# Two 64-row heads in one column block of the stack, the row maximum carried in the stack, and one set of bias blocks for both score products

## The chip, the cores and the metric

The kernel runs on one core of one Trainium2 chip. The metric is the device time of one execution in microseconds, taken as the median of the runs.

## The reference, cut to what matters

It is a two-layer decoder over 16 sequences of 128 tokens, 128 channels, 16 heads of 8 channels. Each of the six sublayers adds its result to `x` and normalises. Three of them are multi-head attentions, and only these are touched:

```
energy = einsum('bhqd,bhkd->bhqk', q, k) + bias          # layer 0, self: bias_table[rel(q - k)]
att    = softmax(energy / (sqrt(128) * temp))            # layer 1, self: causal mask, scale 8 ** -0.5
out    = einsum('bhqk,bhkd->bhqd', att, v) @ W           # layer 1, cross: int mask, scale 8 ** -0.5
```

The others are a single-head cross attention (layer 0), a mixture of 16 experts run four times (layer 0) and a ternary feed-forward with a convolution (layer 1).

## The kernel before

**Stages.** All five engines run one program in the order: loads and constants, attention 0 (16 sequences), the single-head cross attention, the expert stage, attentions 1 and 2 (32 sequences in one pipeline), the last feed-forward. Every engine's queue is written out by hand; semaphores tie them together.

**Chunks.** Four sequences make a chunk of 512 tokens (`CT`); there are 12 chunks. `build_*` projects q, k and v of the next chunk; q and k are split into three bf16 parts (`qkp`; ACT makes part 0, DVE the rest, POOL parts 1 and 2 in `attn_pool`). `attn_sp.restack` stores the parts to DRAM (`parts_q`, `parts_k`) and reads them back into `stack` in `big`: for each head a block of 6 x 8 = 48 rows (six products of parts stand for one product in float32), above it 80 rows of zeros. `stack` is double buffered by chunk (`p`) and holds 16 heads x 512 columns for each of q and k. As `big` also holds the expert weights, its zeros are written by engines: at the start by POOL and ACT, after the expert stage by ACT and DVE (semaphores `zeroed_0`, `zeroed_1`).

**One sequence.** Plain scores (`scores`, bank 0, queries on partitions) are made only for the row maximum, which DVE reduces (`maximum`). DVE splits it into two bf16 terms (`nparts`), PE turns that (the transpose of line 531) and DVE copies the turned block to `mt_sb`. Turned scores (`scores_t`, bank 1, keys on partitions) get the bias or mask, the stack product, and the maximum by one more matmul a head (`m_rows` as stationary, `mt_sb` as moving, line 479). ACT takes the exponential of 1024 columns at a time (`exp_of`, line 557), PE multiplies by `vpad` (which carries a column of ones for the denominator; line 542, output in 32-partition strips), ACT copies that to `osb`, PE turns it, DVE divides, PE turns again and projects, DVE adds to `x`. Both score products come in two halves of eight heads, one bank pair each.

**The pipeline.** In step t the queues hold the scores of sequence t, the turned scores and exponentials of t-1, the value product of t-2, the turn of t-3 and the projection of t-4, with parts of the next chunk's `build` between.

**Bias in attention 0.** `bias_sb` holds two sets of blocks (`w` = 0 for plain, 1 for turned scores), made from two selector tables by PE, stored to DRAM as rows, loaded as blocks into `big` (five DMAs of 512 KB) and copied into place by ACT and DVE.

Of the kernel before, what the change touches and what calls it, by code (L numbers as in the profile page):

```python
# [15 lines left out]
H = 16  # L16
# [17 lines left out]
TERMS = 6  # L34
Q_TERMS = (0, 0, 0, 1, 1, 2)
K_TERMS = (0, 1, 2, 0, 1, 0)


def decoder(nc, a, out):
    ctx = ExitStack()  # L40
    with ctx:
# [11 lines left out]
        bias_dram = nc.dram_tensor("bias_rows", [2, 3, 2 * P, H], BF16)  # L53
# [5 lines left out]
        stack = big[:, :].bitcast(BF16).rearrange("p (c w h t) -> p c w h t", c=2, w=2, h=H)  # L59
# [4 lines left out]
        bias_sb = scratch_b[:, :].bitcast(BF16).rearrange("p (w n h k) -> p w n h k", w=2, n=3, k=P)  # L64
        bias_raw = big[:, 8192:14336].bitcast(BF16).rearrange("p (w n k h) -> p w n h k", w=2, n=3, k=P)
# [22 lines left out]
        m_rows = sb("m_rows", [P, H, P], BF16)  # L88
# [51 lines left out]
        zeroed_0 = sem("zeroed_0")  # L140
        zeroed_1 = sem("zeroed_1")
# [17 lines left out]
        s_free = sem("scores_free")  # L159
        nm_ready = sem("nmax_ready")  # L160
# [87 lines left out]

        def four(ap):
            return ap.rearrange("p (b d) -> p b d", b=4)  # L250
# [44 lines left out]

        def attn_sp(sp, first, last):
# [10 lines left out]
            def restack(n):  # L307
                p = n % 2
                if n >= 2:
                    sp.wait_ge(stacked[p], 192 * (n // 2))  # L310
                for w in range(2):
                    sp.wait_ge(parts_made[p], 2 * (n // 2) + w + 1)
                    sp.dma_start(parts_dram[p][w].ap().rearrange("n d t -> d n t"), qkp[:, p, w, :, :]).then_inc(
                        parts_stored[p][w], 16)
                if n in (0, 1, NCH, NCH + 1):
# [114 lines left out]
        def attn_pe(pe, first, last, beside=lambda step: None):  # L430
# [3 lines left out]
            def scores(g, half):  # L434
# [4 lines left out]
                for b in range(2):  # L439
                    dst = bank[0][:, 512 * b:512 * b + 512]  # L440
                    if s == 0:
                        for n in range(2):
                            m0 = 8 * half + 4 * b
                            pe.matmul(heads(dst), anti_b[:, :], bias_sb[:, 0, n, m0:m0 + 4, :], start=(n == 0),  # L444
                                      stop=False, skip_group_check=True)
# [4 lines left out]
                    for k in range(4):  # L450
                        h = 8 * half + 4 * b + k
                        mm = pe.matmul(dst[:, P * k:P * k + P], stack[:, p, 0, h, P * j:P * j + P],  # L452
                                       stack[:, p, 1, h, P * j:P * j + P], start=False, stop=(k == 3),
                                       skip_group_check=True)
                mm.then_inc(s_ready, 1)

            def scores_t(g, half):
# [4 lines left out]
                for b in range(2):  # L462
                    dst = bank[1][:, 512 * b:512 * b + 512]
                    m0 = 8 * half + 4 * b
                    if s == 0:
                        for n in range(3):
                            pe.matmul(heads(dst), anti_b[:, :], bias_sb[:, 1, n, m0:m0 + 4, :], start=(n == 0),  # L467
# [6 lines left out]
                    for k in range(4):  # L474
                        h = m0 + k
# [8 lines left out]
            for t in range(g0, g1 + 4):  # L484
                if t < g1:
                    if t % CB == 0:
                        n = t // CB
                        pe.wait_ge(stacked[n % 2], 192 * (n // 2) + 192)
# [1276 lines left out]
```

## Time and profile before

| what | value |
|---|---|
| median of 3 runs | 1113.5 us (1111.39 to 1115.6) |
| profiled execution, time | 1113.04 us |
| profiled execution, span | 1111.3 us |
| PE busy / PEld / DVE / ACT / POOL | 82% / 67% / 44% / 48% / 27% |
| mean granted TensorE clock | 0.943 of full speed |
| chain that ended last, by engine | PE 53%, POOL 11%, DVE 10%, DMA 9%, ACT 7%, issue 7% |

A row begins with the start and the length of the operation or window. Times in the rows are microseconds from the span's start. PE is the matmul side of TensorE, PEld its weight loads, SPq and POOLq the queues that issue DMAs. The first score product of attention 0 starts at 44.33, of attentions 1 and 2 at 757.35; the value products of attention 0 end before 207.5, those of the last attention before 1016.

### The profile page before, as it was taken

To read this page: it belongs to the slowest core of one execution; us is meant where nothing else is said; L and a number is where in the kernel's file an instruction comes from. 1 tells how busy PE (TensorE), PEld (TensorE's weight loads), DVE (VectorE), ACT (ScalarE), POOL (GpSimd) and SP (SyncE) were. 2 spreads that over 40 slices of the span, in tenths; PEclk is the share of its full clock that TensorE was granted. 3 is DMA by queue.
4 is the path that set the end of the run, shared out by engine and by line. 5 is a ranking of instruction groups with operands and counts; after the bars stand their busy time and mean duration, and the time that the engine had idled before them with its cause. 6 is when DMAs were issued, how large, how long until landed. Compare 5 with 4: busy or idle time off the path is not lost.

```text
span 1111.3 us, 24690 instructions
## 1 busy us (share of the span) xinstructions
PE 914.1 (82%) x8826; PEld 741.5 (67%) x8826; DVE 487.1 (44%) x1331; ACT 530.0 (48%) x959; POOL 299.7 (27%) x347
## 2 busy tenths in 40 slices
PE   3399999686089989889889999946899999998892
PEld 2166666444089888889888989934677767775452
DVE  4345555344313232223323232334666666674475
ACT  1433334232147666566656666742444434354552
POOL 7011210214402222222222323441422213311123
PEclk9999999897589999999999999977999999999996
DMA  5633030049022222222222223252222333200000
GB/s 151 155 97 91 21 91 2 1 123 325 18 77 85 75 75 75 76 75 82 68 83 68 87 72 87 79 135 76 65 70 82 96 97 94 75 16 2 1 10 29
DMA packets 106119, 85.78 MB, mean 77 GB/s; under 512 B 10513, under 2 KB 96273, under 8 KB 106001
## 3 DMA queue, kind: packets, MB, share of 16 engines
q1 hardware_dynamic: 101584, 74.71, 23.5%
q0 software_dynamic: 4416, 9.45, 2.8%
q8 instruction: 81, 1.33, 0.5%
q14 instruction: 38, 0.30, 0.1%
HBM read 53.28 MB, written 29.80 MB: 75 GB/s over the span
## 4 chain that ended last, share of the span: by engine, by line
PE 53%; POOL 11%; DVE 10%; DMA 9%; ACT 7%; issue 7%; SPq 1%; ACTq 0%; POOLq 0%; DVEq 0%
PE bank L1358 7%; PE bank L1348 7%; PE bank L542 4%; POOL slots_x L1167 4%; POOL scratch_b L1175 4%; PE bank L467 3%; PE bank L479 3%; PE bank L476 3%; PE bank L452 3%; PE bank L444 3%; DMA rest<-slots_x 2%; PE bank L472 2%; PE bank L1490 2%; PE bank L448 2%; ACT scratch_e L557 2%
## 5 line engine op out<-in xcount | busy, mean ns | idle before, releaser
L1358 PE MATMUL bank<-big,qkp 128*128 x1472 | 199.5, 279 | 6.8 <-ACT qkp L1380 5.9
L1348 PE MATMUL bank<-qkp 128*128 128x128 f32 x1472 | 200.6, 280 | 4.9 <-ACT qkp L1374 3.4
L557 ACT ACTIVATE scratch_e<-bank,score_scale 128x1024 f32<-128x1024 f32 x96 | 106.9, 1113 | 192.9 <-PE bank L479 192.9
L1348 PEld LDWEIGHTS bank<-qkp 128*128 128x128 f32 x1472 | 183.3, 196 | 8.7 <-ACT qkp L1374 5.0
L1358 PEld LDWEIGHTS bank<-big,qkp 128*128 128x128 f32 x1472 | 182.1, 195 | 9.7 <-issue 9.6
L616 DVE TENSOR_REDUCE nmax<-bank 128x8 f32<-128x1024 f32 x96 | 117.4, 1223 | 120.1 <-PE bank L452 119.7
L1397 DVE COPY qkp<-bank 128x128 f32<-128x128 f32 x184 | 53.3, 291 | 252.8 <-PE bank L1339 216.2
L1374 ACT COPY qkp<-big 128x512 f32 x184 | 113.7, 618 | 88.5 <-issue 56.0
L1380 ACT ACTIVATE qkp<-bank 128x512 f32<-128x512 f32 x184 | 109.0, 592 | 47.2 <-PE bank L1348 39.2
L601 POOL TENSOR_TENSOR lnv<-lnv,neg_half 128x4 f32<-128x4 f32 (+1 forms) x22 | 24.3, 1103 | 364.8 <-DVE lnv L594 364.8
L1167 POOL DMA_INDIRECT slots_x<-scratch_b,small x64 | 61.9, 967 | 173.0 <-DVE small L1300 155.7
L476 PE MATMUL bank<-big 128*128 128x128 bf16 x768 | 107.5, 221 | 0.0
L479 PE MATMUL bank<-mt_sb,m_rows 128*128 128x128 bf16 x768 | 107.4, 221 | 0.0
L1175 POOL DMA_INDIRECT scratch_b<-slots_y,small x64 | 62.0, 968 | 116.7 <-DMA slots_y<-scratch_b 57.6
L479 PEld LDWEIGHTS bank<-mt_sb,m_rows 128*128 128x128 bf16 x768 | 75.7, 99 | 23.2 <-issue 0.8
L1339 PE MATMUL bank<-ident,rest 128*128 128x128 f32 x184 | 51.6, 282 | 39.8 <-DMA rest<-slots_x 39.7
L452 PEld LDWEIGHTS bank<-big 128*128 128x128 bf16 x768 | 61.3, 101 | 33.1 <-issue 4.6
L476 PEld LDWEIGHTS bank<-big 128*128 128x128 bf16 x768 | 75.8, 99 | 7.6
L606 POOL TENSOR_SCALAR x_all<-x_all,lnv 128x128 f32<-128x128 f32 x96 | 76.8, 811 | 2.3
L452 PE MATMUL bank<-big 128*128 128x128 bf16 x768 | 77.2, 225 | 0.0
L444 PE MATMUL bank<-scratch_b,anti_b 128*128 128x512 bf16 x128 | 40.1, 396 | 26.0 <-DMA big<-parts_k 24.6
L1339 PEld LDWEIGHTS bank<-ident,rest 128*128 128x128 f32 x184 | 27.8, 152 | 41.3 <-issue 41.3
(245 smaller groups left out, 1381.2 us busy)
## 6 DMA issues: line engine op xcount, KB each, us to landing
rest<-slots_x SPq DMA_DIRECT2D x40, 256.0 KB, 2.7
big<-parts_q SPq DMA_DIRECT2D x72, 128.0 KB
big<-parts_k SPq DMA_DIRECT2D x72, 128.0 KB
slots_y<-scratch_b SPq DMA_DIRECT2D x20, 256.0 KB
slots_y<-chunks SPq DMA_DIRECT2D x20, 256.0 KB
parts_q<-qkp SPq DMA_DIRECT2D x12, 384.0 KB, 2.5
parts_k<-qkp SPq DMA_DIRECT2D x12, 384.0 KB, 2.6
big<-in_L_ffn_W SPq DMA_DIRECT2D x1, 4096.0 KB, 20.1
```

What stands on the lines that cost most here:

```text
L452: mm = pe.matmul(dst[:, P * k:P * k + P], stack[:, p, 0, h, P * j:P * j + P], stack[:, p, 1, h, P * j:P * j + P], start=False, stop=(k == ...
L476: pe.matmul(dst[:, P * k:P * k + P], stack[:, p, 1, h, P * j:P * j + P], stack[:, p, 0, h, P * j:P * j + P], start=False, stop=False, skip ...
L479: mm = pe.matmul(dst[:, P * k:P * k + P], m_rows[:, h, :], mt_sb[:, g % 2, :], start=False, stop=(k == 3), skip_group_check=True)
L557: act.activation(probs[g % 2][:, 1024 * half:1024 * half + 1024], bank[1][:, :], ACT.Exp, scale=score_scale[:, s:s + 1]).then_inc(exp_done, 1)
L616: dve.tensor_reduce(nmax[:, 8 * half:8 * half + 8], heads(bank[0][:, :]), AX.X, ALU.max, negate=True).then_inc(s_free, 1)
L1167: pool.indirect_dma_start(out=slots_x[s % 2], out_offset=bass.IndirectOffsetOnAxis(ap=posi[s % 2][:, t:t + 1], axis=0), in_=tok_x[:, t, :] ...
L1175: pool.indirect_dma_start(out=tok_y[h][:, t, :], out_offset=None, in_=slots_y[h], in_offset=bass.IndirectOffsetOnAxis(ap=posi[h][:, t:t + ...
L1339: pe.transpose(pb(j % 2)[:, 0:P], xs_sb[j // GRP % 2][:, D * (j % GRP):D * (j % GRP) + D], ident[:, :]).then_inc(xsT_ready, 1)
L1348: mm = pe.matmul(pb(2 + j % 2)[:, P * c:P * c + P], w1_block[j % 2][:, P * c:P * c + P], xsT_sb[j % 2], start=True, stop=True, skip_group_ ...
L1358: mm = pe.matmul(pb(6 + j % 2)[:, 0:D], hT_sb[j % 2][:, P * c:P * c + P], w2_sb[:, bass.ds(e + P * c, D)], start=(c == 0), stop=(c == FC - 1))
L1374: act.copy(w1_block[j % 2], w1_sb[:, bass.ds(e, FF)]).then_inc(w1_copied, 1)
L1380: act.activation(hT_sb[j % 2], pb(2 + j % 2), ACT.Silu).then_inc(h_made, 1)
```

## The change

**Stack.** Each head now has 64 rows (`ROWS`): eight rows per channel, six of them products of parts, rows 6 and 7 of each eight are holes. Head 2i lies in rows 0 to 63 and head 2i+1 in rows 64 to 127 of column block i, so the stack takes 8192 of the 16384 columns of `big`. The two heads go to different banks (b = 0, 1), and the matmuls alternate between them.

**Maximum.** On the k side the holes of one channel hold ones (placed by DMA for the first two chunks of each pipeline, after zeros from a DRAM row `zero_rows`). On the q side they are zeroed by two more DMAs in each restack, and for each sequence two small DMAs on ACT's queue put the turned maximum there, after the plain scores. The matmuls with `m_rows` are gone, and so are `m_rows`, the engine-written zeros and `zeroed_*`. ACT, not DVE, copies the turned maximum from PSUM.

**Bias.** One set of blocks (three DMAs of 512 KB). For turned scores it is the moving operand as before, for plain scores the stationary one, against `anti_b`, in sixteen matmuls of 128 columns a half in place of four of 512.

**Order.** The value product moves from the end of a step to before the second half of the scores; both halves of the turned scores move back.

```
-TERMS = 6
+TERMS = 8
+ROWS = TERMS * HD
+FIRST_MAX = len(Q_TERMS)
+PIECES = 2 * len(Q_TERMS) + TERMS - FIRST_MAX
-        stack = big[:, :].bitcast(BF16).rearrange("p (c w h t) -> p c w h t", c=2, w=2, h=H)
+        stack = big[:, 0:8192].bitcast(BF16).rearrange("p (c w h t) -> p c w h t", c=2, w=2, h=H // 2)
...
+                if n == NCH:
+                    sp.wait_ge(w1_copied, NB * SECTIONS)
                 if n in (0, 1, NCH, NCH + 1):
-                    sp.wait_ge((zeroed_0, zeroed_1)[p], 1 if n < NCH else 3)
+                    for r in range(FIRST_MAX, TERMS):
+                        sp.dma_start(stack[r:P:TERMS, p, 1, :, :], zero_rows(TERMS * 2)).then_inc(holes_cleared[p], 16)
+                    sp.wait_ge(holes_cleared[p], 16 * 2 * (1 + n // NCH))
+                    for b in range(2):
+                        r0 = ROWS * b + FIRST_MAX
+                        sp.dma_start(stack[r0:r0 + 2, p, 1, :, :], ones_dram.ap()[0:64, :]).then_inc(ones_placed[p], 16)
...
+                for r in range(FIRST_MAX, TERMS):
+                    sp.dma_start(stack[r:P:TERMS, p, 0, :, :], zero_rows(TERMS * 2)).then_inc(stacked[p], 16)
...
-                        sp.dma_start(stack[r:TERMS * HD:TERMS, p, w, :, :],
-                                     parts_dram[p][w].ap()[part].rearrange("(h d) t -> d h t", h=H)).then_inc(
+                        sp.dma_start(stack[r:P:TERMS, p, w, :, :],
+                                     parts_dram[p][w].ap()[part].rearrange("(i e) t -> e i t", i=H // 2)).then_inc(
...
-                        for n in range(2):
-                            m0 = 8 * half + 4 * b
-                            pe.matmul(heads(dst), anti_b[:, :], bias_sb[:, 0, n, m0:m0 + 4, :], start=(n == 0),
-                                      stop=False, skip_group_check=True)
+                        for k in range(4):
+                            for n in range(2):
+                                pe.matmul(dst[:, P * k:P * k + P], bias_sb[:, n, 8 * half + 2 * k + b, :], anti_b[:, :],
+                                          start=(k == 0 and n == 0), stop=False, skip_group_check=True)
...
-                        pe.matmul(dst[:, P * k:P * k + P], stack[:, p, 1, h, P * j:P * j + P],
-                                  stack[:, p, 0, h, P * j:P * j + P], start=False, stop=False,
-                                  skip_group_check=True)
-                        mm = pe.matmul(dst[:, P * k:P * k + P], m_rows[:, h, :], mt_sb[:, g % 2, :], start=False,
-                                       stop=(k == 3), skip_group_check=True)
+                for k in range(4):
+                    for b in range(2):
+                        r0, i = ROWS * b, 4 * half + k
+                        c0 = 512 * b + P * k
+                        mm = pe.matmul(bank[1][:, c0:c0 + P], stack[r0:r0 + ROWS, p, 1, i, P * j:P * j + P],
+                                       stack[r0:r0 + ROWS, p, 0, i, P * j:P * j + P], start=False, stop=(k == 3),
+                                       skip_group_check=True)
...
+                if t < g1:
+                    act.wait_ge(mt_ready, t + 1)
+                    if t >= 2:
+                        act.wait_ge(m_placed, 32 * (t - 1))
+                    act.copy(mt_sb[0:2 * H, t % 2, :], pb(7).bitcast(BF16)[0:2 * H, 0:P]).then_inc(mt_free, 1)
+                    act.wait_ge(mt_free, t + 1)
+                    for b in range(2):
+                        r0 = ROWS * b + FIRST_MAX
+                        act.dma_start(stack[r0:r0 + 2, t // CB % 2, 0, :, P * (t % CB):P * (t % CB) + P],
+                                      mt_sb[H * b:H * b + H, t % 2, :]).then_inc(m_placed, 16)
+                if g0 <= t - 1 < g1:
+                    exp_of(t - 1, 1)
```

PE, one step of attention 1 without a build, before: from the transposed `onorm` (line 504) to the next step's first scores. The second halves of scores and turned scores come first here, the value product last.

```order
L504 MATMUL bank3<-ident,onorm 128x128 [waits z_made,mt_free,onorm_ready]
L448 MATMUL bank0<-causal_b,ident_b 128x512 [waits scores_free]
L452 MATMUL bank0<-big 128x128 x4
L472 MATMUL bank1<-ident_b,causal_b 128x512 [waits exp_done]
L476 MATMUL bank1<-big 128x128
L479 MATMUL bank1<-mt_sb,m_rows 128x128
L513 MATMUL bank3<-wt,oh 128x128 [waits oh_made]
L522 MATMUL bank2<-ident,osb0 128x128 [waits onorm_ready,o_copied]
L531 MATMUL bank3<-ident_b,nparts 128x128 [waits z_made,nmax_ready]
L542 MATMUL bank2<-scratch_e,vpad 32x128 [waits build_free,o_copied,exp_done]
L448 MATMUL bank0<-causal_b,ident_b 128x512 [waits scores_free,stacked1]
```

The same engine in a step of attention 1 of the changed kernel, from the same transpose on (lines 477 and 502 are the stack products, 536 the value product, 569 the turn of the maximum).

```order
L525 MATMUL bank3<-ident,onorm 128x128 [waits z_made,mt_free,onorm_ready]
L536 MATMUL bank2<-scratch_e,vpad 32x128 [waits build_free,o_copied,exp_done]
L471 MATMUL bank0<-causal_b,ident_b 128x512 [waits scores_free]
L477 MATMUL bank0<-big 128x128 x8
L496 MATMUL bank1<-ident_b,causal_b 128x512 [waits exp_done,m_placed]
L502 MATMUL bank1<-big 128x128 x8
L551 MATMUL bank3<-wt,oh 128x128 [waits oh_made]
L560 MATMUL bank2<-ident,osb0 128x128 [waits onorm_ready,o_copied]
L569 MATMUL bank3<-ident_b,nparts 128x128 [waits z_made,nmax_ready]
L496 MATMUL bank1<-ident_b,causal_b 128x512 [waits exp_done]
```

The value product now stands before the second half of the scores, the first half of the turned scores after it, and the second half of the turned scores behind the turn of the next maximum.

ACT, one step of attention 1 before: two exponentials, the copy of `oh` between them, the copy of `osb` last.

```order
L557 ACTIVATE scratch_e<-bank1,score_scale 128x1024 [waits av_done,scores_t_ready]
L569 COPY oh<-bank3 128x128 [waits proj_ready,oh_ready]
L557 ACTIVATE scratch_e<-bank1,score_scale 128x1024 [waits av_done,scores_t_ready]
L578 COPY osb1<-bank2 128x512 [waits o_turned,av_done]
```

ACT in a step of the changed kernel (line 583 is the exponential, 608 the copy of the turned maximum, 612 the two DMAs that place it).

```order
L594 COPY oh<-bank3 128x128 [waits proj_ready,oh_ready]
L600 COPY osb0<-bank2 128x512 [waits o_turned,av_done]
L583 ACTIVATE scratch_e<-bank1,score_scale 128x2x4x128 [waits av_done,scores_t_ready]
L608 COPY mt_sb<-bank3 32x128 [waits m_placed,mt_ready]
L612 DMA big<-mt_sb 2x8x128 [waits mt_free]
L612 DMA big<-mt_sb 2x8x128
L583 ACTIVATE scratch_e<-bank1,score_scale 128x2x4x128 [waits av_done,scores_t_ready]
```

Between the two exponentials stand now the copy and both DMA issues, and the second exponential is the last of the step.

## Rows read from the trace of the kernel before

**Rows 1.** Windows (busy: PE, PEld, DVE, ACT, POOL; clock; DMA share; GB/s): two chunks.

```profile
98.30:138.40 40.10, 39.23 (x448) 26.83 (x446) 21.29 (x50) 13.19 (x18) 8.98 (x12) 1.00 0.23 67
...
803.70:835.30 31.60, 30.23 (x421) 23.20 (x425) 21.84 (x50) 13.67 (x19) 7.69 (x9) 1.00 0.28 80
```

**Rows 2.** Timeline of PE, attention 1, a step without a build: start, us, operation.

```profile
842.16 0.22 PE L531 MATMUL bank<-ident_b,nparts 128*128 128x128 bf16 x1
...
842.31 1.08 PE L542 MATMUL bank<-scratch_e,vpad 128*32 128x128 f32 x32
...
843.32 0.39 PE L448 MATMUL bank<-causal_b,ident_b 128*128 128x512 bf16 x1
...
844.21 0.38 PE L472 MATMUL bank<-ident_b,causal_b 128*128 128x512 bf16 x1
...
844.43 0.22 PE L476 MATMUL bank<-big 128*128 128x128 bf16 x1
...
844.48 0.22 PE L479 MATMUL bank<-mt_sb,m_rows 128*128 128x128 bf16 x1
...
848.52 0.60 PE L522 MATMUL bank<-ident,osb 128*128 128x128 f32 x4
...
849.16 0.22 PE L531 MATMUL bank<-ident_b,nparts 128*128 128x128 bf16 x1
```

**Rows 3.** Timeline, same step: what DVE and ACT do between PE's work.

```profile
840.12 1.23 DVE L616 TENSOR_REDUCE nmax<-bank 128x8 f32<-128x1024 f32 x1 [0.30 <-PE bank L452]
...
842.88 0.21 DVE L655 COPY mt_sb<-bank 128x128 bf16<-128x128 bf16 x1
...
844.41 1.23 DVE L616 TENSOR_REDUCE nmax<-bank 128x8 f32<-128x1024 f32 x1 [1.32 <-PE bank L452]
...
845.48 0.22 PE L479 MATMUL bank<-mt_sb,m_rows 128*128 128x128 bf16 x1
...
845.74 1.11 ACT L557 ACTIVATE scratch_e<-bank,score_scale 128x1024 f32<-128x1024 f32 x1 [1.69 <-PE bank L479]
...
846.91 0.39 PE L472 MATMUL bank<-ident_b,causal_b 128*128 128x512 bf16 x1 [0.16 <-ACT scratch_e L557]
```

**Rows 4.** Timeline of PE, attention 0, a step without a build.

```profile
110.21 1.08 PE L542 MATMUL bank<-scratch_e,vpad 128*32 128x128 f32 x32
...
111.22 0.61 PE L444 MATMUL bank<-scratch_b,anti_b 128*128 128x512 bf16 x2
...
112.54 0.81 PE L467 MATMUL bank<-scratch_b,anti_b 128*128 128x512 bf16 x3
...
119.41 1.08 PE L542 MATMUL bank<-scratch_e,vpad 128*32 128x128 f32 x32
```

**Rows 5.** SP's issues in the timeline: a small load; six pieces of the stack.

```profile
4.50 0.43 SPq L678 DMA_DIRECT2D abias<-in_L_attn_bq  x1
...
803.67 4.17 SPq L323 DMA_DIRECT2D big<-parts_q  x6
```

**Rows 6.** DMA issues: count, KB each, median us to landing; the last from 736 to 760.

```profile
abias<-in_L_attn_bq SPq DMA_DIRECT2D x1, 0.5 KB, 2.3
...
chunks<-in_x_T SPq DMA_DIRECT2D x4, 256.0 KB, 7.5
...
scratch_b<-slots_y,small POOLq DMA_INDIRECT x8, 4.0
```

**Rows 7.** Timeline of the start.

```profile
17.69 2.08 PE L361 MATMUL bank<-w,chunks 128*128 128x128 f32 x8 [1.56 <-DVE rest L399]
...
24.41 0.37 SPq L313 DMA_DIRECT2D parts_k<-qkp  x1
...
44.33 1.01 PE L444 MATMUL bank<-scratch_b,anti_b 128*128 128x512 bf16 x2 [24.57 <-DMA big<-parts_k]
```

**Rows 8.** Timeline between the expert stage and attention 1.

```profile
738.64 0.36 SPq L313 DMA_DIRECT2D parts_k<-qkp  x1
...
757.35 0.61 PE L448 MATMUL bank<-causal_b,ident_b 128*128 128x512 bf16 x1 [18.51 <-DMA big<-parts_k]
```

More of the change, by code:

```diff
@@ L449, in scores @@
                                   skip_group_check=True)
[L450 to L453, printed above, removed]
+                for k in range(4):
+                    for b in range(2):
+                        r0, i = ROWS * b, 4 * half + k
+                        c0 = 512 * b + P * k
+                        mm = pe.matmul(bank[0][:, c0:c0 + P], stack[r0:r0 + ROWS, p, 0, i, P * j:P * j + P],
+                                       stack[r0:r0 + ROWS, p, 1, i, P * j:P * j + P], start=False, stop=(k == 3),
                                        skip_group_check=True)
@@ L504, in attn_pe @@
                     pe.transpose(pb(7)[:, 0:P], onorm[:, :], ident[:, :]).then_inc(oh_ready, 1)
+                if g0 <= t - 2 < g1:
+                    g = t - 2
+                    p, j = g // CB % 2, g % CB
+                    pe.wait_ge(exp_done, 2 * g + 2)
+                    if g:
+                        pe.wait_ge(o_copied, g)
+                    pe.wait_ge(build_free, nbuild(g // CB, "v") + 1)
+                    for h in range(H):
+                        r, q = 32 * (h % 4), h // 4
+                        mm = pe.matmul(pb(4)[r:r + 32, P * q:P * q + P], vpad[:, p, j, h, :],
+                                       probs[g % 2][:, P * h:P * h + P], start=True, stop=True,
+                                       skip_group_check=True)
+                    mm.then_inc(av_done, 1)
                 if t < g1:
@@ L735, in prep_act @@
             act.wait_ge(bias_loaded, 16 * len(BIAS_TERMS))
-            for w, n in BIAS_TERMS[1::2]:
-                act.copy(bias_sb[:, w, n], bias_raw[:, w, n]).then_inc(bias_spread, 1)
+            for n in BIAS_TERMS[1::2]:
+                act.copy(bias_sb[:, n], bias_raw[:, n]).then_inc(bias_spread, 1)
             act.wait_ge(const_made, CONSTS)
-            act.wait_ge(bias_spread, len(BIAS_TERMS))
-            act.copy(big[:, 8192:16384].rearrange("p (n d) -> p n d", d=D), over(zero_t[:, :], 64)).then_inc(
-                zeroed_1, 1)
         LATE = 2 + 3 + 1 + 4 + 4 + 4 + 1 + 1 + FC
         FRONT = 4 + 2 + 3 + 1
-        CONSTS = 2 + 4 + 4 + 1 + 4
+        CONSTS = 2 + 2 + 4 + 1 + 4
+        ZERO_AT = 2 + 2 + 4 + 1 + 1
         def prep_pool(pool):
@@ L775, in prep_pool @@
             pool.memset(ones_b[:, :], 1.0).then_inc(const_made, 1)
-            step(pool.memset(m_rows[:, :, :], 0.0))
-            for n in range(2):
-                step(pool.affine_select(out=m_rows[:, :, :], in_=m_rows[:, :, :], compare_op=ALU.not_equal, fill=1.0,
-                                        base=-H * n, pattern=[[-1, H], [0, P]], channel_multiplier=1))
-            pool.memset(big[:, 0:8192], 0.0).then_inc(zeroed_0, 1)
+            pool.memset(zero_t[:, :], 0.0).then_inc(const_made, 1)
             diagonal(causal_b[:, :], [[-1, P]], 0, 1, NEG, ALU.is_ge).then_inc(const_made, 1)
@@ L1422, in decoder @@
         magic_t = scratch_b[:, 5700:5701]
-        hs = [big[:, 2048 * n:2048 * n + 2048].rearrange("p (c t) -> p c t", c=FC) for n in range(2)]
+        hs = [big[:, 8192 + 2048 * n:10240 + 2048 * n].rearrange("p (c t) -> p c t", c=FC) for n in range(2)]
         hq_b = [scratch_e[:, 2560 + 256 * n:2816 + 256 * n].bitcast(BF16) for n in range(2)]
@@ L1651, in _ @@
             build_first(NCH, lambda *b: build_act(act, *b))
-            act.wait_ge(w1_copied, NB * SECTIONS)
-            act.copy(big[:, 4096:8192].rearrange("p (n d) -> p n d", d=D), over(zero_t[:, :], 32)).then_inc(zeroed_0, 1)
-            act.wait_ge(y_ready, NB * SECTIONS)
-            act.copy(big[:, 12288:16384].rearrange("p (n d) -> p n d", d=D), over(zero_t[:, :], 32)).then_inc(
-                zeroed_1, 1)
             def beside(step):
```

140 lines of the change are left out of this document (63 added, 77 removed).

## The prediction, made before the changed kernel ran

> **What bounds the kernel now.** I read the windows of one chunk in each attention first: PE is busy 39.23 of 40.10 us in attention 0 and 30.23 of 31.60 in attention 1, at the full granted clock, while DVE and ACT stay under 22 and 14 us [rows 1]. So PE sets the pace there, and these stages (some 163 and 259 us by the starts and ends in the table's text) are what the change touches. Next the timeline of one step without a build. In attention 1 the maximum is turned at 842.16 and again at 849.16: a step is 7.00 us [rows 2]. In attention 0 the value product starts at 110.21 and 119.41: 9.20 us [rows 4]. Four steps leave 31.6 - 28.0 = 3.6 and 40.1 - 36.8 = 3.3 us a chunk for the builds. In the rows of PE the reader is to see how near each operation follows the last. A stack matmul of 128 columns and the maximum's matmul start 0.05 to 0.06 apart (0.055 below). A half of plain scores takes 843.32 to 844.21, 0.89, which leaves (0.89 - 8 x 0.055) / 2 = 0.22 for a matmul of 512 columns [rows 2]. The profiled execution's own time is 1113.04, 1.7 over its span and 0.5 under the median shown; the sum goes against 1113.04.
>
> **PE, what goes and what comes.** The sixteen matmuls with `m_rows` go: 0.88 us a sequence. The plain bias costs 16 x 0.055 = 0.88 a half in place of 4 x 0.22: nothing either way. The other 32 matmuls a sequence now have 64 rows, in neighbours that use different halves of the array and different banks. The trace has no such pair. Its nearest rows are the value products, whose 32 records in strips of 32 output partitions fill 1.08 us, (1.08 - 0.28) / 31 = 0.026 apart, while four full fp32 records stand (0.60 - 0.27) / 3 = 0.11 apart [rows 2]: strips of columns do run side by side. Halves of rows may or may not; the bounds are 0.028 and 0.055 a matmul, I take 0.04. Against that stands the change of shape: after the value product's last start (842.31 + 0.80) the next matmul waits till 843.32, 0.21, some 0.1 more than the spacing. Eight changes a step between 128 and 64 rows cost 0 to 8 x 0.15 = 1.2; I take 0.4.
>
> So in attention 1 a half of either score is 0.44 + 0.32 = 0.76 (0.66 to 0.88). What is left of PE's step is 7.00 - 2 x 0.89 - 2 x (0.44 + 0.88) = 2.58, and the step's work 4 x 0.76 + 2.58 + 0.4 = 6.0. In attention 0 the plain half was 111.22 to 112.54, 1.32 [rows 4], the turned one 6 x 0.22 + 0.88 = 2.20, the rest 2.16. Now 2 x 1.20 + 2 x 1.64 + 2.16 + 0.4 = 8.24 (7.45 to 9.5).
>
> **What is late next.** In attention 1 PE no longer sets the step alone, as the new order makes a circle through ACT and DVE. From the turn of the maximum: 0.26 until ACT starts (as from 845.48 to 845.74), 0.21 for the copy that DVE did, then two DMA issues on ACT, with the second exponential queued behind them [rows 3]. The trace has no issue on ACT; a small one on SP takes 0.43, a piece of the stack 4.17 / 6 = 0.70 [rows 5]. These have few descriptors, so I take 0.47 with the gap. Then exponential 1.11, 0.06 to PE (846.85 to 846.91), value product 1.01 (842.31 to 843.32), second plain half until DVE starts 1.09 - 0.13 = 0.96 (843.32 to 844.41 before), maximum 1.23, and 0.81 from its end (841.35) to the turn, which also waits for the addition to `x` [rows 2, 3]. The sum is 0.47 + 0.94 + 1.11 + 0.06 + 1.01 + 0.96 + 1.23 + 0.81 = 6.59; with a change of shape 6.7 (6.5 to 6.9, 7.1 at 0.70 an issue). DVE loses its 0.21 and was no bound. In attention 0 the same circle has the turned half before the exponential, 1.9 + 1.11 + 0.06 + 1.01 + 1.4 + 1.23 + 0.81 = 7.5, under PE's 8.24.
>
> The gains: attention 0, 16 x (9.20 - 8.24) = 15. Attention 1 and 2, 32 x 0.3 = 10. Builds stood on PE with 3.6 a chunk; PE now idles some 0.7 a step, so a part hides, but ACT's part of q lies ahead of the copy of the maximum: 1.0 a chunk, 8 in all (0 to 16). Two pipelines fill a little later: -2.
>
> **Start and turn of stages.** POOL's zeros and `m_rows` go. The residual of k is there by 17.69, but its parts are stored only at 24.41 [rows 7]; with POOL free it lies between the two, and I take 19.5, as POOL has only its two operations on them left. Behind it on SP now come two DMAs of zeros (1.4), their landing (2.3, [rows 6]), two of ones (0.9), two more of zeros and the twelve pieces. Before, pieces took from 27.1 (24.41 + 0.37 + 2.3) to 44.33, 17 us, far over their issue of 8.4: they were bound by data. Each wrote 8 partitions; now 16. If that makes them as quick as their issue, 14 x 0.70 + 2.3 = 12.1 and the first score is at 36.6; if not, 17 x 14 / 12 = 19.8 and 44.3. I take 37.5: 7 gained. After the expert stage: from 738.64 the same steps give 755.7 (or 763.4) against 757.35 [rows 8]: 1.5 gained, though ACT and DVE lose their zeroing altogether. The Trainium skill ("DMA: Bandwidth & Descriptors", Why a DMA increments its semaphore by 16 and not by 1) lets a DMA run on the largest number of engines up to 16 that divides the slowest dimension of both sides, 8 before and 16 now; by it the 36.6 and 755.7 hold. In the chunks the pieces start a step and a half in, and 12 to 14 us is less than the 2.5 steps that are left, so they stay hidden.
>
> Sum: 15 + 10 + 8 + 7 + 1.5 - 2 = 39.5, so 1113.0 - 39.5 = 1073.5; I say 1074.
>
> **Rivals.** *The pairs run fully side by side and nothing is paid for changing shape.* The strips of the value product speak for it. Attention 0 at 7.5 (16 x 1.7 = 27), attention 1 at 6.5 (16), builds 12, start and turn 10, filling -2: 1050. The Trainium skill ("TensorE: Matmul & The Clock Gate", Part 3) says just this of small matmuls in different row groups.
>
> *Each change of shape empties the array.* A matmul of 128 columns is recorded for 0.22 but spaced 0.055 [rows 2], so 0.15 is to be had at each of eight changes. Attention 0 at 7.84 + 1.2 = 9.0 (3 gained), attention 1 at 6.95 by the circle (2), builds 0, start and turn 8, filling -2: 1102. The Trainium skill ("TensorEngine Tiling (Array Packing)", Key Properties) states that a change of tiling mode drains TensorE, which would be this case.
>
> *Slower: the maximum lands late.* PE's first turned half waits for both DMAs, and all of PE is queued behind it. The circle is 0.47 + 0.47 + landing + 0.76 + 0.7 (projection, turn) = 2.4 + landing in attention 1, 3.3 + landing in attention 0. It decides from a landing of 4.6 and 5.9. A small DMA alone lands in 2.3, POOL's gathers beside the restack in 4.0, loads queued behind pieces in 7.5 [rows 6]. The maximum has ACT's own queue, which speaks against 7.5. If it took 7.5 in the two steps of four that overlap the pieces: 16 x 2.9 + 8 x 1.6 = 59 lost there, 12 gained in the other steps, 8.5 at start and turn, -2 for filling: 1154.
>
> *No change.* An issue of 0.70 makes attention 1's step 7.1 to 7.2 (5 lost) and pieces as slow as before lose 6 at the turn (763.4), against 3 to 10 gained in attention 0 and 2 lost in filling: 1116 in the middle, within 0.5% of before.
>
> **How the numbers follow.** Forecast (1060 to 1092) 0.45; side by side 0.17; emptied array 0.18; late maximum 0.13; no change 0.07. The first three are faster by over 0.5% (5.6 us, about what a measurement of this kernel can tell from no change): 0.80; same 0.07; slower 0.13. The range reaches from the side-by-side case, 1045, up past the emptied array to 1110, which leaves out the late maximum and a part of no change.
>
> **What would show it.** Line 479's group gone; line 502's and 477's starts 0.03 to 0.055 apart; a gap at each change from 512 columns to 64 rows; a step of 6.7 in attention 1 with ACT's second exponential right behind the issues, and of 8.2 in attention 0; first scores at 37 or 38. Waits of PE for `big<-mt_sb` would mean the late maximum, and PE busy all of attention 1 with steps near 7 the emptied array. Steps that are longer while every engine idles would make all of this wrong.

## The result and the profile after

The changed kernel takes 1095.75 us (median of four runs, 1092.97 to 1097.96) against 1112.6 for the kernel before on the same chip: a ratio of 0.984, with a 95% interval of 0.981 to 0.988. It is faster by 17 us where 39.5 were forecast. In the profiled executions the spans are 1111.3 and 1091.2, 20.1 apart, and the working below goes by these.

The windows of one chunk, attention 0 and then attention 1, between two stores of k's parts. These answer to [rows 1].

```profile
core 0: us, PE busy (x) PEld busy (x) DVE busy (x) ACT busy (x) POOL busy (x), PEclk, DMA share, GB/s
90.87:128.04 37.17, 36.51 (x478) 23.27 (x476) 19.83 (x46) 14.47 (x22) 8.95 (x11) 1.00 0.38 80
848.05:879.38 31.33, 26.59 (x338) 14.26 (x337) 19.77 (x42) 14.63 (x24) 8.92 (x11) 1.00 0.47 95
```

In attention 1 PE went from 30.23 busy us a chunk to 26.59, yet the chunk hardly shrank (31.60 to 31.33): PE is no longer what sets the step. In attention 0 it still is, 36.51 of 37.17.

The timeline of one sequence in attention 1, PE, ACT and DVE together, from one turn of the maximum (line 569) to the next. It answers to [rows 2] and [rows 3].

```profile
833.70 0.22 PE L569 MATMUL bank<-ident_b,nparts 128*128 128x128 bf16 x1 [0.31 <-DVE x_all L676]
833.76 0.60 PE L496 MATMUL bank<-ident_b,causal_b 128*128 128x512 bf16 x2
833.96 0.26 ACT L608 COPY mt_sb<-bank 32x128 bf16<-32x128 bf16 x1 [0.26 <-PE bank L569]
834.24 1.28 ACTq L612 DMA_DIRECT2D big<-mt_sb  x2
834.29 0.40 PE L502 MATMUL bank<-big 64*128 64x128 bf16 x8
834.62 0.61 PE L471 MATMUL bank<-causal_b,ident_b 128*128 128x512 bf16 x2
835.62 1.11 ACT L583 ACTIVATE scratch_e<-bank,score_scale 128x1024 f32<-128x1024 f32 x1 [1.41 <-PE bank L502]
836.78 1.08 PE L536 MATMUL bank<-scratch_e,vpad 128*32 128x128 f32 x32 [0.53 <-ACT scratch_e L583]
837.80 0.61 PE L471 MATMUL bank<-causal_b,ident_b 128*128 128x512 bf16 x2
838.78 1.22 DVE L653 TENSOR_REDUCE nmax<-bank 128x8 f32<-128x1024 f32 x1 [1.87 <-PE bank L477]
841.15 0.22 PE L569 MATMUL bank<-ident_b,nparts 128*128 128x128 bf16 x1
```

Read it as a circle. The turn at 833.70 is followed by ACT's copy, by two DMA issues of 1.28 together, and only then by the second exponential, at 835.62. PE waits 0.53 for it with the value product (836.78); behind that stand the second plain half (837.80), DVE's maximum (838.78 to 840.00) and the next turn, at 841.15 with a build in between and 0.77 behind the maximum where there is none. That adds to 1.92 + 1.11 + 0.05 + 1.02 + 0.98 + 1.22 + 0.77 = 7.07 us, which is what the quiet steps of attentions 1 and 2, those without a build, take (7.06 to 7.10 by their turns). Before it was 7.00. The rows also show the prices on PE: eight 64-row matmuls fill 0.40 us, (0.40 - 0.22) / 7 = 0.026 apart, and a group that starts at 834.29 is followed at 834.62, 0.12 later than eight such spacings.

All issues of the placing DMA: how many, duration in ns (least, median and most), and first and last start.

```profile
L612 ACTq DMA_DIRECT2D big<-mt_sb x96: 620/621/1243, 49.0 to 988.2; - x96
```

The same for a sequence of attention 0, which answers to [rows 4].

```profile
101.21 1.11 ACT L583 ACTIVATE scratch_e<-bank,score_scale 128x1024 f32<-128x1024 f32 x1 [2.45 <-PE bank L502]
102.06 0.21 PE L569 MATMUL bank<-ident_b,nparts 128*128 128x128 bf16 x1
102.38 1.47 PE L491 MATMUL bank<-scratch_b,anti_b 128*128 128x512 bf16 x6
103.78 0.40 PE L502 MATMUL bank<-big 64*128 64x128 bf16 x8
104.11 1.07 PE L467 MATMUL bank<-anti_b,scratch_b 128*128 128x128 bf16 x16
...
105.44 0.33 PE L525 MATMUL bank<-ident,onorm 128*128 128x128 f32 x1
105.69 1.08 PE L536 MATMUL bank<-scratch_e,vpad 128*32 128x128 f32 x32
106.83 1.07 PE L467 MATMUL bank<-anti_b,scratch_b 128*128 128x128 bf16 x16
110.85 0.22 PE L569 MATMUL bank<-ident_b,nparts 128*128 128x128 bf16 x1
```

The step is 110.85 - 102.06 = 8.79, against 9.20 before and 8.24 forecast. A turned half is 104.11 - 102.38 = 1.73 and a plain half 105.44 - 104.11 = 1.33. After the turn PE stands until 102.38, 0.26 longer than the 0.06 seen at 833.70: the turned half 1 goes to the PSUM bank from which ACT still reads half 0, until 102.32.

SyncE's issues behind the store of k's parts at the turn to attention 1, and the first score, with the wait that ended there. These answer to [rows 7] and [rows 8]; at the start the same rows run from 19.48 to a first score at 39.81.

```profile
724.02 0.36 SPq L325 DMA_DIRECT2D parts_k<-qkp  x1
724.43 1.23 SPq L333 DMA_DIRECT2D big<-zero_rows  x2
730.38 0.57 SPq L337 DMA_DIRECT2D big<-ones_rows  x2
731.00 1.18 SPq L342 DMA_DIRECT2D big<-zero_rows  x2
732.23 3.81 SPq L346 DMA_DIRECT2D big<-parts_q  x6
736.08 3.81 SPq L346 DMA_DIRECT2D big<-parts_k  x6
744.44 1.03 PE L471 MATMUL bank<-causal_b,ident_b 128*128 128x512 bf16 x2 [20.22 <-DMA big<-parts_k]
```

Between the end of the zeros' issue (725.66) and the ones (730.38) SyncE waits 4.7 us for the zeros to land, and the last piece lands 4.5 us after its issue ends (739.89 to 744.44). The first score comes 20.4 us after the store; before it was 18.7.

Where the 20.1 us come from, term by term, in the two profiled executions:

| term | forecast | measured | how |
|---|---|---|---|
| steps of attention 0 | 15 | 6.0 | 15 intervals of turns x (9.20 - 8.80) |
| steps of attentions 1 and 2 | 10 | -2.2 | 31 intervals x (7.00 - 7.07) |
| builds, less the filling | 6 | 13.2 | what is left of both stages from first score to last turn |
| start | 7 | 4.5 | first score 44.33 to 39.81 |
| turn to attention 1 | 1.5 | -1.7 | 18.7 to 20.4 after the store |
| elsewhere | 0 | 0.3 | |
| sum | 39.5 | 20.1 | |

### The profile page after: what moved, and what is told of

Same layout as the page of the kernel before. It is cut to its first block, busy times and chain, and to the rows that moved or that the text cites. A ratio compares the mean times of both kernels' runs of the same rounds, so it can differ in the third digit from the quotient of the medians.

```text
span 1091.2 us, 24009 instructions
## 1 busy us (share of the span) xinstructions
PE 873.4 (80%) x8434; PEld 658.0 (60%) x8434; DVE 460.0 (42%) x1280; ACT 524.8 (48%) x1003; POOL 284.5 (26%) x339
## 3 DMA queue, kind: packets, MB, share of 16 engines
q8 instruction: 78, 1.28, 0.5%
## 4 chain that ended last, share of the span: by engine, by line
PE 42%; DMA 13%; DVE 11%; POOL 10%; ACT 9%; issue 8%; ACTq 4%; SPq 3%; POOLq 0%; DVEq 0%
PE bank L1379 7%; PE bank L1369 7%; POOL slots_x L1188 4%; PE bank L491 4%; POOL scratch_b L1196 4%; ACT scratch_e L583 4%; DVE nmax L653 3%; ACTq L612 3%; DMA big<-mt_sb 3%; PE bank L467 3%; PE bank L536 3%; DMA rest<-slots_x 2%; PE bank L1511 2%; SPq L346 2%; PE bank L477 2%
## 5 line engine op out<-in xcount | busy, mean ns | idle before, releaser
L536 PE MATMUL bank<-scratch_e,vpad 128*32 128x128 f32 x1536 | 52.5, 278 | 18.6 <-ACT scratch_e L583 18.0
L536 PEld LDWEIGHTS bank<-scratch_e,vpad 128*32 128x32 f32 x1536 | 39.5, 110 | 30.3 <-ACT scratch_e L583 27.6
L467 PE MATMUL bank<-anti_b,scratch_b 128*128 128x128 bf16 x512 | 35.9, 226 | 22.4 <-DMA big<-parts_k 20.1
L491 PE MATMUL bank<-scratch_b,anti_b 128*128 128x512 bf16 x192 | 47.0, 381 | 3.1 <-ACT scratch_e L583 1.9
L467 PEld LDWEIGHTS bank<-anti_b,scratch_b 128*128 128x128 bf16 x512 | 30.5, 101 | 28.4 <-issue 21.4
L502 PEld LDWEIGHTS bank<-big 64*128 64x128 bf16 x768 | 21.9, 95 | 41.5 <-issue 41.5
L1511 PE MATMUL bank<-scratch_b,w1taps 128*128 128x512 f32 x96 | 44.5, 601 | 2.7 <-ACT scratch_b L1567 2.7
```

The lines of the kernel that those rows point to most:

```text
L467: pe.matmul(dst[:, P * k:P * k + P], bias_sb[:, n, 8 * half + 2 * k + b, :], anti_b[:, :], start=(k == 0 and n == 0), stop=False, skip_gro ...
L491: pe.matmul(heads(dst), anti_b[:, :], bias_sb[:, n, 8 * half + b:8 * half + 8:2, :], start=(n == 0), stop=False, skip_group_check=True)
L536: mm = pe.matmul(pb(4)[r:r + 32, P * q:P * q + P], vpad[:, p, j, h, :], probs[g % 2][:, P * h:P * h + P], start=True, stop=True, skip_grou ...
```

## Experiments

Ratios are to the kernel before, with 95% intervals. Differences in us are between medians, the changed kernel at 1095.75. The kernel before had medians of 1112.6 to 1113.9 beside these runs, so a difference of a microsecond or two between two kernels says nothing.

**One issue for the maximum.** The ones go to the new rows as well.

```diff
-for b in range(2):
-    r0 = ROWS * b + FIRST_MAX
-    act.dma_start(stack[r0:r0 + 2, ...], mt_sb[H * b:H * b + H, t % 2, :]).then_inc(m_placed, 16)
+act.dma_start(stack[FIRST_MAX:P:ROWS // 2, ...], mt_sb[0:2 * H, t % 2, :]).then_inc(m_placed, 16)
```

> The four rows that the maximum takes in the stack are moved to one stride (high and low part 32 partitions apart), so that ScalarE places them with one DMA instruction a sequence in place of two; nothing else changes. My theory, that two issues of 0.62 us stand in the circle exponential - value product - second plain half - maximum - turn and set the step of attentions 1 and 2: the second exponential starts 1.2 to 1.3 us after the turn in place of 1.92, a steady step falls from 7.07 to 6.4 or 6.5 us, and 32 steps plus a little in attention 0 give 12 to 20 us: a time ratio to the changed kernel of about 0.985. Rival, PE sets the step with its own work and changes of shape: a step near 7.0 and a gain under 4 us. Rival, the issue costs by its descriptors (0.62 for 16 runs, so 1.2 for 32): no gain at all.

1079.9 us, ratio 0.970 (0.966 to 0.975): 15.9 us under the changed kernel. The group of the issues, and the circle of one sequence:

```profile
L610 ACTq DMA_DIRECT2D big<-mt_sb x48: 533/543/1123, 49.5 to 974.0; - x48
```

```profile
826.82 0.22 PE L569 MATMUL bank<-ident_b,nparts 128*128 128x128 bf16 x1
827.36 0.54 ACTq L610 DMA_DIRECT2D big<-mt_sb  x1
828.10 1.11 ACT L583 ACTIVATE scratch_e<-bank,score_scale 128x1024 f32<-128x1024 f32 x1 [0.78 <-PE bank L502]
```

The exponential starts 1.28 us after the turn, not 1.92, and the quiet step is 6.44 us. Twice as many runs (contiguous stretches of 256 bytes) in one issue cost 0.54 us, so the price is that of the instruction. The steps of attention 0 stay at 8.79. The theory holds, and both rivals fall. The last row also shows the end of this gain: the issue is over at 827.90, and what ended ACT's wait is line 502, PE's turned half. In this step the placing no longer holds the exponential back.

**Four issues.** One row of `stack` for each DMA.

```diff
-for b in range(2):
-    act.dma_start(stack[r0:r0 + 2, ...], mt_sb[H * b:H * b + H, t % 2, :]).then_inc(m_placed, 16)
+for b in range(4):
+    r0 = ROWS * (b // 2) + FIRST_MAX + b % 2
+    act.dma_start(stack[r0:r0 + 1, ...], mt_sb[8 * b:8 * b + 8, t % 2, :]).then_inc(m_placed, 16)
```

> The same placing with four DMA instructions a sequence in place of two, one for each row. By my theory each issue more costs 0.5 to 0.62 us in the circle: a step of attentions 1 and 2 of 8.1 to 8.3 us against 7.07, some 32 to 40 us more there, and some 10 more in attention 0, where the copy, the issues and the exponential reach past the 8.8 us: 35 to 50 us slower in all. If PE sets the step by itself, under 10 us slower. If an issue costs by its descriptors, half as many each: no change.

1162.5 us, ratio 1.043 (1.039 to 1.047), 67 us slower than the changed kernel, more than I expected. Each issue has a median of 0.627, and a quiet step at full clock is 8.39 us, which is 7.07 + 1.32 and fits the theory. But other quiet steps take 9.5 to 10.1. One quiet step of each kind, from turn to turn (columns as in the first windows), shows a second cost:

```profile
816.52:824.91 8.39, 5.95 (x80) 3.08 (x81) 4.98 (x10) 3.48 (x6) 0.00 (x0) 1.00 0.36 77
854.42:863.91 9.49, 7.35 (x81) 3.76 (x81) 3.94 (x9) 3.48 (x6) 0.00 (x0) 0.82 0.19 60
```

The same work takes 1.1 us more at a granted clock of 0.82. From 760 to 1000 the clock is 0.91, with PE busy 180.0 of 240 us; in the changed kernel it is 0.99 in the same stretch, with PE busy 200.8. From 789 to the last turn thirteen intervals of turns ran at 0.82 to 0.87, so the clock explains some 15 us of the 67 (an estimate, 13 x 1.1 to 1.2). One value product, at 829.32 behind a wait of 1.86, took 1.92 us where it takes 1.08 at full clock. That PE's longer waits are what lowers the clock fits both runs, but no run changed the one without the other.

**No placing.** The DMA is left out, so the maximum is not subtracted, and PE waits for ACT's copy (`mt_free`) in place of `m_placed`.

```diff
-    act.dma_start(stack[r0:r0 + 2, ...], mt_sb[...]).then_inc(m_placed, 16)
-pe.wait_ge(m_placed, 32 * t)
+pe.wait_ge(mt_free, t)
```

> ScalarE copies the turned maximum but places it with no DMA at all (left out: the maximum is not subtracted before the exponential). PE waits for the copy in its place. My theory, the issues stand in the circle of attentions 1 and 2: with one issue the second exponential began 1.28 us after the turn, with two 1.92; with none it begins when PE has its scores, about 1.0 us after it, and a steady step falls from 6.44 (one issue) and 7.07 (two) to about 6.15, where PE's own work of some 6.1 us takes over: 28 to 32 us faster than the changed kernel, nothing of it in attention 0, where a step stays at 8.8. Rival, a wait elsewhere (the maximum, the projection) holds the step at 6.4 with one issue already: then the step stays at 6.4 and the gain is that of one issue, 16 us.

1076.4 us, ratio 0.966 (0.962 to 0.969): 19 us under the changed kernel and only 3.5 under one issue, whose interval overlaps this one's. I expected 28 to 32. The quiet step did fall, to 6.22, but many steps with a build or the statistics stand at the same 6.85, 6.95 and 8.00 as with one issue, so something else binds there. What binds the quiet step now is a second circle, through the PSUM bank of the turned scores:

```profile
967.29 1.11 ACT L583 ACTIVATE scratch_e<-bank,score_scale 128x1024 f32<-128x1024 f32 x1
968.46 0.60 PE L496 MATMUL bank<-ident_b,scratch_b 128*128 128x512 bf16 x2
969.48 1.11 ACT L583 ACTIVATE scratch_e<-bank,score_scale 128x1024 f32<-128x1024 f32 x1 [0.88 <-PE bank L502]
970.65 1.08 PE L536 MATMUL bank<-scratch_e,vpad 128*32 128x128 f32 x32
971.66 0.60 PE L471 MATMUL bank<-scratch_b,ident_b 128*128 128x512 bf16 x2
972.53 0.61 PE L496 MATMUL bank<-ident_b,scratch_b 128*128 128x512 bf16 x2
973.51 1.11 ACT L583 ACTIVATE scratch_e<-bank,score_scale 128x1024 f32<-128x1024 f32 x1 [1.12 <-PE bank L502]
```

Exponential, turned half, exponential, value product, plain half, turned half, and at 973.51 the exponential of half 0 again: 6.22 us. At 968.46 the turned half follows the end of the exponential (968.40) by 0.06 and not the turn (968.09). It is this circle of which attention 0 shows the first part.

**Not alternating.** Both loops of stack matmuls run over `b` outside and `k` inside.

```diff
-for k in range(4):
-    for b in range(2):
+for b in range(2):
+    for k in range(4):
```

> The eight 64-row matmuls of a half are issued as four on the upper half of the array and then four on the lower half, in place of alternating. The number of changes between 128 and 64 rows stays. If alternating is what lets neighbours run side by side (0.026 us apart), they now stand 0.055 apart: a half takes 0.2 us more, 0.8 a sequence in PE's work; the circle holds one such half, so attentions 1 and 2 lose 0.2 a step or 6 us, attention 0 loses 0.6 to 0.8 a step or 11: 12 to 20 us slower in all. Rival, rows side by side pay nothing that the steps see: under 3 us.

1095.2 us, ratio 0.983 (0.980 to 0.987): no different from the changed kernel, where I expected 12 to 20 us more. The group of eight fills 0.41 in place of 0.40 (at 829.19 and 830.06) and a step of attention 0 takes 8.86 in place of 8.79, so alternating is hardly needed. Left open by this: whether the halves of the array run side by side at all.

**Upper half only.** Every odd head is computed from the rows of its even neighbour, so the scores are not the reference's.

```diff
-r0, i = ROWS * b, 4 * half + k
+r0, i = 0, 4 * half + k
```

> All eight 64-row matmuls of a half use the upper half of the array (so every odd head is computed with the rows of its even neighbour: its scores are not the reference's). In the order with four above and then four below they stood 0.026 us apart just as in alternation. If the lower half takes up its four while the upper half still works, eight on one half alone stand 0.055 apart and a half's group takes 0.60 us in place of 0.40; a step of attention 0 is 0.8 us longer and one of attention 1 about 0.2. Rival, a matmul of 64 rows is simply twice as quick as one of 128: 0.40 again, and no step changes.

1115.0 us in its one run, 19 more than the changed kernel. The eight of a turned half in attention 0:

```profile
108.75 0.62 PE L502 MATMUL bank<-big 64*128 64x128 bf16 x8
```

(0.62 - 0.22) / 7 = 0.057 apart: on one half of the array a 64-row matmul is no quicker than one of 128 rows, and the 0.026 do come from both halves working at once. A step of attention 0 is 9.66, and one of attention 1 is 7.28, as expected. The Trainium skill ("TensorE: Matmul & The Clock Gate", Part 3) has matmuls in different row groups run concurrently, and the trace agrees.

**Masks in pairs.** On top of one issue, each mask matmul of 128 rows becomes two of 64, each of which uses its own rows of the mask twice, so the mask is not the reference's.

```diff
-pe.matmul(heads(dst), ident_b[:, :], over(row, 4), start=True, ...)
+for n in range(2):
+    for b in range(2):
+        r = slice(64 * b, 64 * b + 64)
+        pe.matmul(heads(bank[0][:, 512 * b:512 * b + 512]), ident_b[r, :], over64(row[r, :]), start=(n == 0), ...)
```

> One issue for the maximum, and in attentions 1 and 2 each mask matmul of 128 rows is split into two of 64 rows, upper half for bank half 0 and lower half for bank half 1, so that a half of the scores holds no change of shape (each half uses its own rows of the mask twice: the mask is not the reference's). My theory, a change costs 0.11 us and halves of the array run side by side: the mask takes 0.43 us as before, four of eight changes a step are gone, a half of scores takes 0.76 in place of 0.87, and the circle, which holds one half, gives a step of 6.33 against 6.44: 3 to 6 us faster than one issue alone. Rival, the four mask matmuls follow one another (0.85 us): a half takes 1.2 us, the step 6.8, 10 to 14 us slower. Rival, changes of shape cost nothing of their own: no difference.

1074.5 us, ratio 0.966 (0.964 to 0.969), 5.4 us under one issue by the medians, though the two intervals overlap. The quiet step is clearer: 6.23 against 6.44. The second plain half, and the start of the turned one:

```profile
967.75 0.61 PE L471 MATMUL bank<-scratch_b,ident_b 64*128 64x512 bf16 x4
968.19 0.39 PE L488 MATMUL bank<-big 64*128 64x128 bf16 x8
968.41 0.60 PE L503 MATMUL bank<-ident_b,scratch_b 64*128 64x512 bf16 x4
```

A half without a change of shape takes 0.66 us, with two it takes 0.87: (0.87 - 0.66) / 2 = 0.105 a change. The Trainium skill ("TensorEngine Tiling (Array Packing)", Key Properties) says that a change of tiling mode drains TensorE. The trace has a price for each change and puts it at 0.105 us, less than the 0.15 that the emptied-array rival was worked out with. Of the four changes taken away, two shorten the way round: one before DVE's maximum (which starts at 968.62, 0.87 behind the mask's first start and not 0.98) and one before the exponential, which with one issue waits for PE (2 x 0.105 = 0.21).

**Early zeros.** On the changed kernel, `restack` issues the zeros of a fresh buffer ahead of the stores of the parts.

```diff
+if n in (0, 1, NCH, NCH + 1):
+    for w in (1, 0):
+        for r in range(FIRST_MAX, TERMS):
+            sp.dma_start(stack[r:P:TERMS, p, w, :, :], zero_rows(TERMS * 2)).then_inc(...)
 for w in range(2):
     sp.wait_ge(parts_made[p], 2 * (n // 2) + w + 1)
     sp.dma_start(parts_dram[p][w]..., qkp[:, p, w, :, :])...
```

> The zeros for the empty rows of a fresh stack buffer are issued before the two stores of the parts in place of behind them, so that SyncE's wait for their landing lies beside the residuals; the ones still come behind that wait. My theory of the start and of the turn to attention 1 (4.4 to 4.9 us of landing wait and two or four issues of 0.6 ahead of the twelve pieces): the first piece goes out 6.3 us sooner at both places, the first score of attention 0 falls from 39.8 to about 33.5 and that of attention 1 from 20.4 to about 14 us behind the store of k's parts, 12 us gained in all, with 1 or 2 more at the second chunks. Rival, the pieces are bound by what they move: then the last piece lands 17 us after the store whatever is ahead of it, and the gain is under 5 us.

1081.2 us, ratio 0.971 (0.966 to 0.976): 14.5 us under the changed kernel. SyncE at the turn, and the first score:

```profile
718.17 0.36 SPq L334 DMA_DIRECT2D parts_k<-qkp  x1
...
722.09 3.76 SPq L350 DMA_DIRECT2D big<-parts_q  x6
725.89 3.81 SPq L350 DMA_DIRECT2D big<-parts_k  x6
732.92 1.04 PE L475 MATMUL bank<-causal_b,ident_b 128*128 128x512 bf16 x2 [14.55 <-DMA big<-parts_k]
```

The first scores come at 32.62 (39.81) and 14.75 us after the store (20.4). The theory of the zeros' landing holds: the first score comes 7.2 us sooner at the start and 5.7 at the turn. The gain at the turn is not 6.3, as the pieces now wait until 722.09 for what they read, and the last piece lands 3.2 us after its issue.

**Both.** The two diffs of one issue and of early zeros together.

> One issue for the maximum together with the early zeros, both as before, and nothing else. They act at different places (the circle of attentions 1 and 2; the start and the turn), so their gains of 15.9 and 14.5 us should add: 1065 to 1067 us against the changed kernel's 1095.7, a ratio to the kernel before of 0.957. If the earlier start is given back at the weights that are loaded behind the pieces, 1070.

1058.9 us, ratio 0.951 (0.948 to 0.953), 36.8 us under the changed kernel, against a sum of 30.4. The intervals of the two single gains are some 5 us wide to either side, so the 6.4 more may be scatter. A part of it shows in the traces: the fourth interval of turns in attention 1, in which the second chunk's pieces are awaited, is 8.60 us in the changed kernel, 10.23 with one issue, 7.46 with early zeros and 7.02 with both. This is the fastest kernel here.

**The placing on SyncE.** On top of both, in attentions 1 and 2.

```diff
+for g in range(CB * first, CB * last):
+    sp.wait_ge(mt_free, g + 1)
+    sp.dma_start(stack[FIRST_MAX:P:ROWS // 2, ...], mt_sb[0:2 * H, g % 2, :]).then_inc(m_placed, 16)
+    ...   # behind it a portion of the restack of the next chunk
```

> Built on the kernel with one issue and early zeros. In attentions 1 and 2 the one placing DMA of a sequence is issued by SyncE's queue in place of ScalarE's, and SyncE's restack of the next chunk is cut into portions behind the placings of its first three sequences. My theory: the second exponential then starts when PE has its scores, 1.0 us after the turn, as with no placing at all, and the step is 6.22 us by the circle that PSUM bank 1 makes (exponential, turned half, exponential, value product, plain half, turned half) in place of 6.44: 5 to 7 us faster than one issue with early zeros, 1052 to 1054 us. Rival, the placing stands behind pieces on SyncE (3.8 us) and lands late, PE waits for it in one or two steps of four: no gain or up to 10 us slower.

1076.3 us, ratio 0.969 (0.965 to 0.973): 17 us slower than with both. What PE waited for between 737 and 972 (us in all, times, the longest):

```profile
PE bank L504 <- DMA big<-parts_k: 8.0, 6, 1.9
PE bank L529 <- DMA big<-mt_sb: 7.5, 6, 2.3
```

The rival's mechanism is right, and from both sides: maximums stand behind pieces, and pieces behind maximums. It cost more than the 10 us that the rival allowed. The quickest step, near the end, is 6.17 where it is 6.33 with both, which fits the exponential's part of the theory; the quiet steps of the chunks before it take 6.7 or more.

**Copy late.** On top of one issue.

```diff
+if g0 <= t - 1 < g1:
+    exp_of(t - 1, 1)
 if t < g1:
     ...   # the copy and the placing of the maximum
-if g0 <= t - 1 < g1:
-    exp_of(t - 1, 1)
```

> The kernel with one issue, but ScalarE does the second exponential before it copies and places the turned maximum. This tests how near the maximum is to being late. By the theory the exponential then starts 1.0 us after the turn and ends at 2.1, the copy and the issue take until 2.9, and PE wants the rows some 4.0 us after the turn. A landing of 2.0 to 2.5 us after the issue, as small DMAs of SyncE have it, is 0.9 to 1.4 too late: PE waits for the placed maximum in every step, attentions 1 and 2 have steps of 7.2 to 7.6 us, and the kernel is 25 to 35 us slower than with the copy first (1080), nothing in attention 0, where PE wants the rows later. Rival, a placing of 8 KB lands within 1.1 us: no waits and steps of 6.2 to 6.3, 5 us faster than 1080.

1097.2 us, ratio 0.987 (0.983 to 0.991), 17 us slower than one issue, where I expected 25 to 35. In a quiet step:

```profile
898.45 0.54 ACTq L612 DMA_DIRECT2D big<-mt_sb  x1
898.51 0.30 PE L525 MATMUL bank<-ident,onorm 128*128 128x128 f32 x1 [0.52 <-issue]
900.63 0.60 PE L496 MATMUL bank<-ident_b,scratch_b 128*128 128x512 bf16 x2
```

PE takes the rows at 900.63 without a wait, so the placing landed within 1.64 us of the issue's end (898.99), quicker than the 2.0 that I had taken. The quiet step is 6.86 for another reason: line 525 waits for the copy, which frees its bank (0.52). Over the 32 steps PE still waits for the placing eight times, 13.7 us in all and 2.8 at most. In the changed kernel it waits 6.7 us in seven times. So the maximum does land late where pieces are in flight.

## Why the prediction missed

The direction was right, and 1095.75 lies in the range, but less than half of the gain came.

**The step of attentions 1 and 2: wrong, and it is the first cause.** The circle was the right mechanism, and its terms from the value product on came out as forecast. The failing term was that from the turn to the second exponential, put at 0.47 + 0.94 = 1.41 and measured at 1.92. The issue is 0.62, not 0.47 with its gap; I took a small DMA of SyncE as the nearest row, and the pieces at 0.70 lay nearer. The rest is 0.05 in the copy and 0.12 in gaps. That alone turns the 6.6 of the working into 7.07, and the forecast's gain of 10 into a loss of 2.2. One issue gave 15.9 us back. The text had "7.1 at 0.70 an issue" as the far end of the price, and the truth was close to it.

**Attention 0: wrong in size.** The halves came out right, by two errors that cancel: matmuls 0.026 apart in place of 0.04 (0.4 us less a step), and changes of shape at 8 x 0.105 = 0.84 in place of 0.4. The sum of the four halves is 2 x 1.33 + 2 x 1.73 = 6.12, against 6.08 forecast with the changes. What failed is the rest, taken over from before as 2.16 and measured as 8.79 - 6.12 = 2.67, 0.51 more. Of the 0.51, 0.26 is the wait for the exponential that reads the bank of the turned scores. I had not drawn this second circle, though the kernel has one bank pair for both halves. The other 0.25 is in the starts of the value product, the transposes and the projection among new neighbours: 105.69 to 106.83 is 1.14 where it was 1.01, and 105.44 to 105.69 is 0.25 where it was 0.12 (114.73 to 114.85). Why these are longer was not tested.

**Builds: low, and part of the 13.2 is no build.** 13.2 with the filling against 6. Over five chunks of turns (from 811.31 before, from 796.47 after) what stands above the quiet steps is 4.3 us a chunk before and 2.8 after; the window of [rows 1] gave 3.6. As forecast, a part hides where PE now waits: the step that holds one group of the build took 7.71 against 7.00 without it, and now takes 7.45 against 7.07. The forecast did not have two further things. The longest step of a chunk, in which PE waits for DVE's addition to `x`, fell from 9.56 with a wait of 2.08 (the turn at 898.24) to 8.69 with a wait of 1.36 (the turn at 881.16). And in the profiled execution of the kernel before, two intervals of turns ran at a lower granted clock, that from 898.24 and that from 963.58:

```profile
898.24:907.44 9.20, 9.16 (x105) 7.25 (x105) 4.72 (x11) 2.62 (x4) 0.00 (x0) 0.81 0.58 157
```

They took 9.20 and 9.15 where their like took 7.54 to 7.62 at full clock. That is 3.2 us of the 13.2; the changed kernel had one such interval, from 763.28. What the rest consists of was not tested. So a good part of the gain that makes up for the missed steps was not foreseen.

**Start: right in kind, 2.5 short.** The store of k's parts came at 19.48, as worked out (19.5), and pieces are now bound by their issue at 0.635 each. The zeros were given 2.3 us to land and took 4.4, and the last piece 4.8.

**Turn to attention 1: wrong.** The same landing, at 4.7 where 2.3 was taken, and 4.5 for the last piece, make 20.4 out of 17.1. Early zeros took 5.7 of it away, which shows that the zeros' wait was on the path; the 4.5 of the last piece was seen, not varied. The rule on 16 engines that I drew from the Trainium skill ("DMA: Bandwidth & Descriptors", Why a DMA increments its semaphore by 16 and not by 1) fits the issue-bound pieces, but it did not carry the 36.6 and 755.7, which rested on a landing of 2.3.

**The rivals.** Side by side was true of the array and false of the time. The emptied array named 1102 and came nearest of the rivals, but for another reason: its price is real, 0.105 a change, and off the path in attentions 1 and 2 except for one change, that to the plain half's stack products ahead of DVE's maximum. The late maximum was real in seven steps of attentions 1 and 2, 6.7 us in all, and not in 16 steps of 2.9.

## What to carry to other kernels

When a change takes work from the busiest engine, draw the circle through the other engines and count each DMA issue on a computing engine as an operation on it, of 0.54 to 0.63 us on ScalarE here; lay the rows out so that one issue does. Draw a second circle for each buffer that is written and read by halves. Where a fresh buffer needs filling, issue the fill before the data is awaited, and give it its own landing in the sum.

## What was new about the hardware

- The price of a DMA issue on ScalarE hardly depends on its size: medians of 0.627 for 8 runs, 0.621 for 16 and 0.543 for 32 runs of 256 bytes each.
- 64-row matmuls of 128 columns on two halves of the array stand 0.026 to 0.027 us apart whether they alternate or come four and four; on one half they stand 0.057 apart.
- A change between 128 and 64 rows costs 0.105 us of PE's time.
- Waits of PE may cost twice: with four issues a sequence the granted clock from 760 to 1000 was 0.91 in place of 0.99, quiet steps took 9.5 and more at 0.82 to 0.83 in place of 8.39, and the kernel lost some 15 us more than the issues explain (67 against 32 x 1.32 + 10).
